# Layer norms applied by ACT as scale times x plus shift, in a vision tower with attention, MLP and a quantised feed-forward

**Trace summary.** How to read it: one execution, slowest core, us unless ns; L and a number is a source line. 1 busy time by engine, 2 the same in 40 slices (tenths; PEclk the granted TensorE clock), 3 DMA queues, 4 the chain that set the end, 5 groups by cost and what they waited for, 6 DMA issues and landing times. The chain is left out here.

```text
span 1539.4 us, 42380 instructions
## 1 busy us (share of the span) xinstructions
PE 1191.9 (77%) x15133; PEld 998.4 (65%) x15133; DVE 950.7 (62%) x2343; ACT 768.3 (50%) x1675; POOL 782.9 (51%) x962
## 2 busy tenths in 40 slices
PE   4786878888889997888888879988888888523651
PEld 3564767777668886777777768876777777412240
DVE  3544776676625555767666445546777777355986
ACT  2341665666633223666666622225666666411862
POOL 3331665565645543656555635534666666664030
PEclk9887899988869997988888879999999999755875
DMA  7531121111100002112111000002211111100002
GB/s 224 192 127 52 54 62 58 55 52 53 31 1 0 0 12 66 54 51 60 53 51 55 15 1 0 0 26 63 58 57 52 55 52 53 53 0 0 0 1 78
DMA packets 121009, 74.34 MB, mean 48 GB/s; under 512 B 14524, under 2 KB 117694, under 8 KB 120933
## 3 DMA queue, kind: packets, MB, share of 16 engines
q1 hardware_dynamic: 120932, 73.33, 15.8%
HBM read 51.09 MB, written 21.88 MB: 47 GB/s over the span
## 5 line engine op out<-in xcount | busy, mean ns | idle before, releaser
L479 POOL TENSOR_TENSOR prob_parts<-probs,prob_parts 128x352 f16<-128x352 f32 x384 | 321.1, 853 | 249.3 <-ACT prob_parts L600 247.4
L597 ACT ACTIVATE probs<-prob_scores 128x352 f32<-128x352 f32 (+1 forms) x576 | 273.2, 474 | 157.2 <-PE prob_scores L1135 153.4
L1159 PE MATMUL attended<-v,prob_parts 128*128 128x17 f16 x6336 | 253.8, 173 | 65.5 <-POOL prob_parts L479 45.6
L1159 PEld LDWEIGHTS attended<-v,prob_parts 128*128 128x128 f16 x6336 | 231.3, 99 | 107.0 <-POOL prob_parts L479 68.3
L806 DVE TENSOR_REDUCE row_max<-max_scores 128x2 f32<-128x352 f32 x384 | 195.1, 518 | 101.2 <-PE max_scores L1106 97.4
L482 POOL TENSOR_TENSOR prob_parts<-probs,prob_parts 128x384 f16<-128x384 f32 x192 | 171.5, 914 | 109.1 <-ACT prob_parts L603 107.4
L1106 PE MATMUL max_scores<-kT,qT 128*128 128x176 f16 (+2 forms) x1152 | 203.9, 265 | 17.9 <-DMA kT<-qk_saved 13.3
L1135 PE MATMUL prob_scores<-qT,kT 128*128 128x176 f16 (+2 forms) x1152 | 200.6, 260 | 1.3 <-ACT prob_parts L600 1.3
L600 ACT ACTIVATE prob_parts<-prob_scores 128x352 f16<-128x352 f32 x384 | 179.8, 468 | 0.0
L505 POOL TENSOR_TENSOR pixel_parts<-hid,pixel_parts 128x490 f16<-128x490 f32 x96 | 113.5, 1209 | 56.8 <-DVE pixel_parts L902 56.8
L1106 PEld LDWEIGHTS max_scores<-kT,qT 128*128 128x128 f16 x1152 | 116.7, 107 | 24.6 <-DMA kT<-qk_saved 13.8
(11 more groups left out here) (214 smaller groups left out, 2171.5 us busy)
## 6 DMA issues: line engine op xcount, KB each, us to landing
qk_saved<-stage_hi SPq DMA_DIRECT2D x48, 192.0 KB, 2.0
qk_saved<-stage_lo SPq DMA_DIRECT2D x48, 192.0 KB, 2.1
qT<-qk_saved SPq DMA_DIRECT2D x144, 64.0 KB, 2.2
kT<-qk_saved SPq DMA_DIRECT2D x144, 64.0 KB, 2.2
pixels<-in_pixels SPq DMA_DIRECT2D x8, 768.0 KB, 5.3
hid<-in_pixels SPq DMA_DIRECT2D x8, 768.0 KB, 6.1
qT<-qk_saved SPq DMA_DIRECT2D x144, 32.0 KB, 1.8
kT<-qk_saved SPq DMA_DIRECT2D x144, 32.0 KB, 1.8
```

Source lines behind the costliest of these rows:

```text
L479: pool.tensor_tensor(local_view(lo), probs[hd % PB][:, 0:2 * WIDE].rearrange("p (a c) -> p a c", a=2), local_view(hi), ALU.subtract).then_ ...
L597: act.activation(probs[hd % PB][:, 0:width], scores[:, 0:width], ACT.Exp, scale=1 / SS).then_inc(exp_done, 1)
L1159: last = pe.matmul(out[:, t, hd, :], lhsT=pr[:, x, col:col + P], rhs=v[b][:, w, kt, hd, :], start=first_part, stop=True, skip_group_check= ...
```

**Starting point.**

| | before |
|---|---|
| median of 3 runs | 1546.69 us (1538.38 to 1551.9) |
| profiled execution, its own time | 1541.21 us |
| its span in the trace | 1539.4 us |
| mean granted clock of PE | 0.861 |
| busy: PE, PE weight load | 1191.9 us (77%), 998.4 us (65%) |
| busy: DVE, ACT, POOL | 950.7 us (62%), 768.3 us (50%), 782.9 us (51%) |

**Task.**

```python
def _ln(x, w, b):
    mu = x.mean(-1, keepdims=True)
    var = ((x - mu) ** 2).mean(-1, keepdims=True)
    return (x - mu) * jax.lax.rsqrt(var + EPS) * w + b

for l in range(2):
    q, k, v = heads(_ln(h, ln1_w[l], ln1_b[l]) @ qkv_w[l].T)      # 12 heads of 16
    attn = softmax(where(local_mask, q @ k.T * scale * temp[l], -1e9))
    h = h + (attn @ v) @ proj_w[l].T + proj_b[l]
    xm = _ln(h, ln2_w[l], ln2_b[l])
    h = h + gelu(xm @ fc1_w[l].T + fc1_b[l]) @ fc2_w[l].T + fc2_b[l]
h = h + causal_attention(_layernorm(h), w_in + 8 * B_in @ A_in, ...)   # softmax over the keys so far
y = _layernorm(h)
h = h + quantised_ffn(y)      # needs the largest |y| of each channel over all tokens before its first matmul
```

**Modification.** The norm's application moves to ACT: `activation(Identity, bias=shift, scale=rstd)`, that is rstd * x + shift, with shift = -mean * rstd made by DVE in one 128 x 2 `scalar_tensor_tensor`. DVE's place in its list keeps the shift alone; ACT's application gets a place in ACT's list: in attention between the exponentials of heads 6 and 7, in the MLP between the gelu and the high part of the turned norm, in the quantised part one image ahead of the copy of the turned image. The power on POOL waits, in addition, until the norm of two images before has been applied.

```diff
@@ POOL, tower: rstd_of
             pool.wait_ge(moments_ready, count(s, 2, n, 2))
+            need(pool, xn_ready, count(s, 2, n, -2))
             pool.tensor_tensor(var_eps[b][:, :], moments[b][:, :, 1], eps[:, :], ALU.add).then_inc(var_ready, 1)
@@ ACT, tower
+        def norm_apply(stage, n, b):
+            s = norms[stage]
+            act.wait_ge(shift_ready, count(s, 1, n, 1))
+            need(act, x_turned, count(s, 1, n, -1))
+            for t in range(2):
+                act.activation(xn[b][:, t * D:(t + 1) * D], h[:, n, t * D:(t + 1) * D], ACT.Identity,
+                               bias=shift[b][:, t:t + 1], scale=rstd[b][:, t:t + 1]).then_inc(xn_ready, 1)
@@ ACT, attention step
                 if has_current:
-                    for hd in range(6, HEADS):
+                    exponentials(n, 6)
+                if within(far):
+                    norm_apply(att_stage[l], far, 1 - b)
+                elif following and far < IMAGES + 2:
+                    norm_apply(att_stage[l] + 1, far - IMAGES, 1 - b)
+                if has_current:
+                    for hd in range(7, HEADS):
                         exponentials(n, hd)
@@ ACT, MLP
                         gelu(i * 2 + u + 1, 1 - u)
+                        norm_apply(mlp_stage[l], i * 2 + u + 2, u)
                         x_high(mlp_stage[l], i * 2 + u + 2, u)
+                following["norm"](0)
                 gelu(IMAGES - 1, 1)
                 following["start"]()
+                following["norm"](1)
@@ DVE, tower (called where norm_apply was, in attention and MLP)
-        def norm_apply(stage, n, b):
+        def norm_shift(stage, n, b):
             s = norms[stage]
-            dve.wait_ge(moments_ready, count(s, 2, n, 2))
             dve.wait_ge(rstd_ready, count(s, 1, n, 1))
-            need(dve, x_turned, count(s, 1, n, -1))
-            for t in range(2):
-                dve.tensor_scalar(xn[b][:, t * D:(t + 1) * D], h[:, n, t * D:(t + 1) * D],
-                                  moments[b][:, t, 0:1], rstd[b][:, t:t + 1],
-                                  ALU.subtract, ALU.mult).then_inc(xn_ready, 1)
+            need(dve, xn_ready, count(s, 2, n, -2))
+            dve.scalar_tensor_tensor(shift[b][:, :], moments[b][:, :, 0], -1.0, rstd[b][:, :], ALU.mult,
+                                     ALU.mult).then_inc(shift_ready, 1)
@@ POOL, quantised part
-        def norm_apply(n, b):
-
-            need(pool, y_turned, n - 1)
-            pool.wait_ge(f_rstd, n + 1)
-            for t in range(2):
-                pool.tensor_scalar(y[b][:, t * D:(t + 1) * D], h[:, n, t * D:(t + 1) * D], moments[b][:, t, 0:1],
-                                   rstd[b][:, t:t + 1], ALU.subtract, ALU.mult).then_inc(y_ready, 1)
-
-        reciprocal_root(0, 0)
         for n in range(IMAGES):
-            if within(n + 1):
-                reciprocal_root(n + 1, 1 - n % 2)
-            norm_apply(n, n % 2)
+            reciprocal_root(n, n % 2)
@@ ACT, quantised part (norm_apply as in the tower, with f_shift, y and y_turned)
+        norm_apply(0, 0)
         for n in range(IMAGES):
             if n == 8:
                 scale_w2()
             if n == 13:
                 w2_out()
+            if within(n + 1):
+                norm_apply(n + 1, 1 - n % 2)
             y_out(n, n % 2)
@@ DVE, quantised part (norm_shift as in the tower, with f_rstd, y_ready and f_shift)
         norm_stats(0, 0)
         norm_stats(1, 1)
+        norm_shift(0, 0)
+        norm_shift(1, 1)
         for n in range(IMAGES):
             if within(n + 2):
-                dve.wait_ge(y_ready, 2 * n + 2)
                 norm_stats(n + 2, n % 2)
+                norm_shift(n + 2, n % 2)
```

More of the change, by code:

```diff
@@ L204, in tower @@
     rstd = [sb(f"rstd{i}", [P, 2], F32) for i in range(2)]
+    shift = [sb(f"shift{i}", [P, 2], F32) for i in range(2)]
     minus_half = sb("minus_half", [P, 2], F32)
@@ L262, in tower @@
     rstd_ready = sem("rstd_ready")
+    shift_ready = sem("shift_ready")
     xn_ready = sem("xn_ready")
@@ L605, in step @@
             def step(n, b):
-                ahead, next_one, done = n + 2, n + 1, n - 1
+                far, ahead, next_one, done = n + 3, n + 2, n + 1, n - 1
                 has_ahead, has_next, has_current, has_done = (within(m) for m in (ahead, next_one, n, done))
@@ L637, in start @@
                 qk_high(0, 0, 1)
-            return dict(start=start, run=lambda: attention_steps(act, -1, step))
+            return dict(norm=lambda m: norm_apply(att_stage[l], m, m), start=start,
+                        run=lambda: attention_steps(act, -1, step))
         def mlp(l, following):
@@ L653, in run, with start @@
                         gelu(i * 2 + u + 1, 1 - u)
+                        norm_apply(mlp_stage[l], i * 2 + u + 2, u)
                         x_high(mlp_stage[l], i * 2 + u + 2, u)
+                following["norm"](0)
                 gelu(IMAGES - 1, 1)
                 following["start"]()
+                following["norm"](1)
             return dict(run=run)
-        run_phases(attention, mlp, lambda first: first["start"]())
+        def start(first):
+            first["norm"](0)
+            first["start"]()
+            first["norm"](1)
+        run_phases(attention, mlp, start)
     @block.vector
@@ L867, in step @@
                 if has_norm:
-                    norm_apply(*image_of(far), 1 - b)
+                    norm_shift(*image_of(far), 1 - b)
                 if has_next:
@@ L890, in norm @@
                 norm_stats(stage, m, m)
-                norm_apply(stage, m, m)
+                norm_shift(stage, m, m)
             return dict(norm=norm, x_out=lambda: x_out(stage, 0, 0), low=low,
@@ L919, in run @@
                         norm_stats(stage, n + 2, u)
-                        norm_apply(stage, n + 2, u)
+                        norm_shift(stage, n + 2, u)
                         hidden_high(n + 1, 1 - u)
@@ L1356, in feed_forward @@
     rstd = [sb(f"f_rstd{i}", [P, 2], F32) for i in range(2)]
+    shift = [sb(f"f_shift{i}", [P, 2], F32) for i in range(2)]
     minus_half = sb("f_minus_half", [P, 2], F32)
@@ L1400, in feed_forward @@
     f_rstd = sem("f_rstd")
+    f_shift = sem("f_shift")
     y_ready = sem("y_ready")
@@ L1472, in reciprocal_root @@
             pool.wait_ge(f_moments, 2 * n + 2)
+            need(pool, y_ready, 2 * n - 2)
             pool.tensor_tensor(var_eps[b][:, :], moments[b][:, :, 1], eps[:, :], ALU.add).then_inc(f_var, 1)
@@ L1522, in w2_out, with norm_apply @@
             act.activation(w2_row[:, :], banks[4][:, 0:D], ACT.Copy).then_inc(spread_read, 1)
+        def norm_apply(n, b):
+            act.wait_ge(f_shift, n + 1)
+            need(act, y_turned, n - 1)
+            for t in range(2):
+                act.activation(y[b][:, t * D:(t + 1) * D], h[:, n, t * D:(t + 1) * D], ACT.Identity,
+                               bias=shift[b][:, t:t + 1], scale=rstd[b][:, t:t + 1]).then_inc(y_ready, 1)
+        norm_apply(0, 0)
         for n in range(IMAGES):
@@ L1577, in norm_stats, with norm_shift @@
                 dve.bn_aggr(moments[b][:, t, :], stats[b][:, t, :]).then_inc(f_moments, 1)
+        def norm_shift(n, b):
+            dve.wait_ge(f_rstd, n + 1)
+            need(dve, y_ready, 2 * n - 2)
+            dve.scalar_tensor_tensor(shift[b][:, :], moments[b][:, :, 0], -1.0, rstd[b][:, :], ALU.mult,
+                                     ALU.mult).then_inc(f_shift, 1)
         def y_ends_of(n):
```

**Predicted.** Prediction: PE, stopped by oT, bounds attention; PE the MLP; POOL, then DVE, the quantised y stage. Gains of 42 us in attention, nothing in the MLP and 11 us quantised make 53 us: 1546.7 - 53, about 1494 us, range 1460 to 1529.

**After the run.** Run time went down by 4.7%.

The kernel after takes 1475.26 us, the median of four runs (1471.1 to 1477.76), against 1549.3 us for the kernel before beside it: a ratio of 0.953 (95% interval 0.9474 to 0.9586), 74 us less. The profiled execution of the kernel after has a span of 1469.3 us, 70.1 us shorter than the span before, and a mean granted clock of 0.899.

What follows compares the result with a forecast made beforehand.

Steps and rivals of the forecast that it cites:

- PE waits for oT behind the norm, and this is on the path: Attention's output projection: PE waits 63.3 us over 48 images for DVE's oT, behind a later image's norm of 1.58 us.
- oT would be about 1.3 us earlier: Attention, DVE: 1.58 us of norm replaced by one 128x2 operation, so oT comes about 1.3 us earlier, just PE's wait.
- Two thirds of the wait, 42 us, would come back in attention: Attention: of PE's 63.3 us wait 42 us come back, as PE then meets its next releaser (transfers, exponentials, maxima).
- the granted clock was named as an upside: PE stopping less may be granted more than its mean clock of 0.861, bringing more than counted; no size given.
- ACT's two operations would take 0.7 us and cost little: Attention, ACT: two 128x192 operations of 0.35 us each between exponentials 6 and 7, little of it on the path.
- Nothing in the MLP: MLP: PE is nearly always busy and the norm has slack behind the gelu, so no gain.
- 11 us in the quantised part: Quantised part's y stage: 4.1 us per image at POOL's pace becomes about 3.4 us at DVE's, 11 us for 16 images.
- ACT holding back its exponentials while it waits for the shift, the way to a slower kernel: Three attention stages: PE and POOL held back 1 us per image, 48 us less the 11: 1584 us; slower by over 1%, 0.04.

**Why the prediction was right, and which of its terms were off.**

The forecast was 1494 us, within 1460 to 1529; measured were 1475.26 us, 74 us less than before. The main cause of the gain: in attention the norm of a later image stood on DVE ahead of the low part of the turned attention output (`oT`), for which PE's projection waited in every step, and the change took it away from there. That is shown, not argued: the old kernel with nothing changed but the order on DVE, the norm right behind `oT`, took 1472.9 us, although DVE still applied every norm. That ACT does it now is not what makes attention faster.

Point by point:

- **PE waits for oT behind the norm, and this is on the path: right.** PE's wait at the projection fell from 63.3 us to 28.1 us over the 48 images (10.6 us of either are two waits of 5.3 us at the ends of the local attentions, which no order of DVE's list changed), and the three attentions from 338.3, 336.1 and 309.9 us to 315.6, 312.0 and 299.6 us. With two operations of the old size put back on DVE ahead of `oT`, ACT still applying the norm, the wait rose to 96.6 us and the kernel took 1595.11 us.
- **oT would be about 1.3 us earlier: 0.93 us.** Of the norm's 1.58 us the forecast left about 0.3 us for the 128x2 shift that takes its place. In a step of the second local attention the shift took 0.65 us, against 0.16 us in the quantised part. In that step POOL was splitting exponentials beside it; in the quantised part's first loop (the y loop) POOL waits for DVE. That POOL is the reason is not shown.
- **Two thirds of the wait, 42 us, would come back in attention: 57.1 us did.** This is the term that was mis-sized, because the granted clock was named as an upside and not counted. In a step of the old kernel's second local attention PE stood still for 1.27 us, and 2 us after it went on the clock was at 0.5 (1.2 GHz) for 7 us, through which PE was busy 6.67 us. With eight matmuls put into PE's wait and nothing else changed, the local attentions got 25.8 us shorter and their clock rose from 0.84 and 0.82 to 0.92 and 0.93; the causal stage, at 0.96 either way, kept its length. So of 46.8 us gained in the two local attentions about half can be had by the clock alone; the other 21 us, and the 10.3 us of the causal stage, are the wait itself, 31 us, less than the 42 us counted. The split is not exact: the matmuls in the wait aren't free of effect on the steps around them, they raised the clock a little further than the change did (0.90 and 0.91), and the old kernel itself varies, from 1538.7 us at a mean clock of 0.864 to 1560.38 us at 0.842 in ten runs. PE's own times point the same way: in the three attentions together its busy time, for the same matmuls, fell by 33.8 us and its idle time by 23.3 us. So the forecast came out near by some luck: the stop gave less than was counted, and the clock, left out of the sum, gave more than the difference.
- **In the local attentions, lateness of oT costs more than itself.** Four kernels give the delay from the start of the maxima of head 5 to `oT`, in a step of the second local attention (nearly every step of both local attentions has the same), and the length of the two local attentions together:

| kernel | delay of oT | two local attentions |
|---|---|---|
| old, norm behind oT | 1.10 us | 614.0 us |
| the change | 1.44 us | 627.6 us |
| old | 2.37 us | 674.4 us |
| the change, old DVE time kept as well | 3.18 us | 713.4 us |

  The two old kernels differ in DVE's order alone: 60.4 us for 1.27 us in 32 images, 1.5 us for each microsecond of delay. The two kernels in which ACT applies the norm give 85.8 us for 1.74 us, 1.5 us again. In the causal stage, where the change brought oT 0.78 us forward in most steps, the 16 images gave back 10.3 us, 0.8 us for each microsecond. There the clock did not fall: it was 1.00 from 1051 to 1321 us of the old kernel, although PE waited about as long for oT as in the local attentions (1.25 us and 1.27 us in steps read one by one). Why the same wait is followed by the low clock in the local attentions and not there stays open.
- **ACT's two operations would take 0.7 us and cost little: they take 0.99 us.** The estimate had been scaled down from an operation with constant scale and no bias tile (468 ns for 352 columns) to 0.35 us for each of the two. One norm operation has 192 columns and took 547 ns in the mean. The Trainium skill (ScalarE: Activation LUTs, section What ACT_TABLE_LOAD costs) gives 186 ns + 0.833 ns a column and 93 ns for each per-partition operand, which for 192 columns with scale and bias would be an estimate of 532 ns; the trace agrees within 4%, with 530 to 561 ns and a median of 550 ns. On the path they show no cost: in the causal stage `oT` is as late in the change as in the old kernel with the norm behind it (1.50 to 1.52 us in all steps of both), and the change is 1.8 us shorter. In the local attentions the change is 13.6 us longer in sum, with oT 0.34 us later in 32 images, which at 1.5 us for each microsecond would be an estimate of 16 us, as much as the whole difference and more.
- **Nothing in the MLP: right.** 115.5 us before and after for the first, 115.8 and 115.4 us for the second.
- **11 us in the quantised part: 13.6 us.** The loop went from 4.11 us per image to 3.30 us; 3.4 us had been counted for it. Here the norm left POOL, and DVE with its round trip to POOL for the root became the pace, as forecast. With this part of the change alone the stage is 61.4 us (61.1 us in the whole change), and the kernel takes 1532.81 us, 0.988 of before (0.9831 to 0.9928).
- **ACT holding back its exponentials while it waits for the shift, the way to a slower kernel: not seen.** ACT's waits for the shift are 26.2 us in 7 instances over the tower, 18.2 us in 5 of them in the three attentions, and there 14.8 us are two waits at the ends of the local stages; so it doesn't wait in every step. Its waits for the scores fell from 153.4 us to 72.3 us.

The old kernel with the norm behind `oT` together with the new quantised part was not run; what it would take is not known.

**What to carry to other kernels.**

Where an engine waits once per step for another that is itself far from full (DVE: 62% of the span), look at what stands ahead of the awaited operation in that engine's list before moving work to a third engine: here putting one later-needed operation behind the awaited one gave the attentions 68.9 us, and moving it to another engine 57.1 us. When PE is the one that waits, count the clock as a term, stage by stage: read the granted clock in the stretches after the wait, and where it has fallen, price the matmuls that run there at the lower level. The wait alone doesn't tell: 1.25 us per step left the clock at 1.00 in the causal stage, while in the local attentions eight matmuls in a wait of 1.27 us were worth 25.8 us. In a loop that several engines pass an image through, take the longest engine's work off it and price the next engine with its round trips: DVE's chain, estimated at 3.4 us per image for the y loop of the quantised part, came to 3.30 us.

**What the runs showed of the hardware that was not expected.**

- PE's granted clock fell from 1.00 to 0.5 after a wait of 1.27 us with no matmul, in the middle of a stage that kept PE busy 81% of the time (273.23 of 336.10 us), and the matmuls that run at 0.5 are stretched: the scores of a head took 0.45 us there, 0.31 us at 1.00. In the causal stage waits of 1.25 us, once per step, left it at 1.00. Matmuls without use, in the wait, took the kernel from 1548.16 us to 1514.47 us.
- The same DVE operation, 128x192 with two per-partition operands, took 372 to 380 ns in the first MLP and up to 970 ns in attention, where POOL splits exponentials beside it, while POOL's operation kept its mean of 851 to 853 ns with the norm on DVE or not. The least, median and longest time of the old kernel's norm operations in ns, first of the first MLP, then of the whole execution:

```profile
L762 DVE TENSOR_SCALAR xn<-h,moments,rstd x28: 372/377/380, 461.8 to 564.2; 128x192 f32 x26, 128x192 f32<-128x192 f32 x2
L762 DVE TENSOR_SCALAR xn<-h,moments,rstd x160: 369/440/970, 117.9 to 1276.2; 128x192 f32 x128, 128x192 f32<-128x192 f32 x32
```

  The Trainium skill (SBUF — State Buffer, section Who interferes with whom) says that a DVE instruction in a 2-port performance mode contends with GpSimd for a shared pair of ports, that whichever issues second is blocked for the whole of the other's instruction, and that a DVE instruction with two SBUF inputs contends with a GpSimd instruction that reads SBUF. The trace agrees as far as DVE is the one that gets longer; in which mode the operation ran and which of the two issued first is not shown.
